# Attention block on one core: the transposition of V moves from beat 6 to beat 5 of each sequence

## The chip, the cores and the metric

The kernel runs on one core of a Trainium2 chip. The metric is the device time of one execution in microseconds (us). Before the change the median of three runs is 1466.25 us (1465.94 to 1467.02); the profiled execution, from which all rows below come, took 1464.45 us, of which 1462.7 us are the span from its first to its last instruction.

## The reference: what is computed

One transformer block with conditioning, for 8 sequences of 512 tokens and 512 features, in float32:

```
cond = silu(c) @ wc.T + bc            # six vectors per sequence: shift, scale, gate, twice
h = ln(x) * (1 + sc1) + sh1
q, k, v = h @ wq.T, h @ wk.T, h @ wv.T    # 16 query heads, 4 key/value heads of 32 features
a = softmax(q k^T / sqrt(32))         # per head 512 x 512
x = x + g1 * ((a v) @ wo.T)
h = ln(x) * (1 + sc2) + sh2
x = x + g2 * (gelu(h @ w1.T + b1) @ w2.T + b2)
```

## The kernel before, in words

The kernel is two parts in a row: attention for all 8 sequences, then the MLP for all 8. The change is in the attention part alone. That part is written out, with no loop on the chip, and all five engines walk through the same list of beats in program order, each engine waiting on semaphores for what it needs.

A sequence has 64 beats (`BEATS`): 4 groups (one for each key/value head) of 16 beats, and in a group 4 key tiles `kt` with 4 query heads `r` each. Beat n of a group has kt = n // 4 and r = n % 4; the text below numbers beats within the group, so (kt 1, r 1) is beat 5. In each beat TensorE does, in this order (function `beat` of `on_tensor`):

1. `scores` (L1146): one product into `key_bank` with 128 keys down and 512 queries across. ScalarE makes exponentials of it (`exp`, L737). There are two `key_bank`s, so a score waits for the exponential two beats back.
2. `rows` (L1133): a product into `row_bank` with the queries down, for the row maxima of the group to come. VectorE reduces it (`row_max`, L894). There are two `row_bank`s, so a row waits for the reduction two rows back. Which row stands in which beat is in `ROW_ITEMS`: one in most beats, two in beat 6 (`TWO_ROWS`), none in beat 10, where the 16 maxima are transposed instead (`turn_max`, L1138), which waits for the last reduction. Beats 11 to 15 begin on the rows of the group after that.
3. at beat 5 (`PV_AT`, `SUM_AT`): the last two tiles of the PV product of the group before (L1155) and the sums of its exponentials (`sums`, L1169), which use 32 columns of the array at a time; at beat 11 the first two tiles of PV of this group.
4. `fill`: the projections and transpositions that `FILL` lists for this beat. `Q3a` to `Q3d` are the quarters of the fourth query projection of this sequence, `T0` to `T3` are transpositions of the next sequence's normalised x (`turn_x`, L1088), `VT` is the transposition of V of this sequence (`turn_v`, L1095: four transposes of 128 x 128).

All fills share two `proj_bank`s in turn. `room` makes a fill wait until the unit two places before it in the order of units has been taken out of its bank. The order is Q3, T0, VT, T1, T2, T3, and so on. So VT waits until VectorE has taken Q3 (`q_low`, L888), T1 until VectorE has taken T0 (`h_low`, L878), and T2 until ScalarE has taken VT.

The other engines take a unit some beats after the beat in which it ended: ScalarE one beat after (`ACT_LAG`: `q_high` L707, `modulate` L688, and `take_vt` L718, which copies V into `v`), two for `h_high` (L694, `COPY_LAG`); VectorE two (`DVE_LAG`: `q_low`) or three (`TURN_LAG`: `h_low` of a T). Q3 and T0 end in beat 3; so VectorE does `q_low` of Q3 in its beat 5, behind that beat's reduction, and `h_low` of T0 in its beat 6, behind that beat's two reductions. Each engine's order within a beat is fixed by its own `beat` function; in VectorE's, reductions come ahead of the takers.

Two sequences are different. The first has no group before it, so beat 5 of its first group has no PV and no sums. The last one uses the table `LAST_FILL` in place of `FILL`; in it the transposition of V stands in beat 6 too.

The functions below stand around the change:

```
L1091  def turn_v(u, v_taken):
L1092      bank = room(u, "VT")
L1093      pe.wait_ge(proj_taken["act"], v_taken)
L1094      for tt in range(TT):
L1095          last = nc.tensor.transpose(bank[...], v_full[...], ident[:, :])
L1096      last.then_inc(proj_ready, 1)
```

Of the kernel before, what the change touches and what calls it, by code (L numbers as in the profile page):

```python
# [39 lines left out]

FILL = {
    (0, 0): ("Q3a", "Q3b", "Q3c", "Q3d T0"),
    (0, 1): ("", "", "VT", ""),
    (0, 2): ("T1", "T2", "", ""),
    (0, 3): ("", "T3", "Ka", ""),
    (1, 0): ("Kb", "", "Kc", "Kd O0abc"),
# [1619 lines left out]
```

## Time and profile before

| what | value |
|---|---|
| median of 3 runs | 1466.25 us (1465.94 to 1467.02) |
| profiled execution | 1464.45 us |
| span of the profiled execution | 1462.7 us |
| busy TensorE, VectorE, ScalarE, GpSimd | 1434.2, 708.5, 708.4, 563.3 us |
| first score of sequences 0, 1, 2 and 7 | 70.89, 146.87, 230.73 and 645.66 us |
| transpositions of V (L1095) | 8, from 80.8 to 655.2 us |

PE is TensorE's product, PEld its weight load, DVE VectorE, ACT ScalarE, POOL GpSimd, SP the engine that issues the DMAs. Products are pipelined and the ends shown for them are modelled: two products whose bars overlap do not run at once at full rate. What PE spends is therefore read from one start to the next.

### The profile page before, as it was taken

The page shows a single profiled execution, that of the slowest core. Times are in us where ns is not written, and L with a number is a line of the kernel's source. Part 1 is how long each engine was busy: PE and PEld are TensorE (multiplying, and loading weights), DVE is VectorE, ACT ScalarE, POOL GpSimd, SP SyncE. Part 2 cuts the span into 40 slices and gives each one's busy share as a digit, 9 for nine tenths or more (in the row PEclk, how much of TensorE's full clock was granted, in tenths as well). Part 3 has the DMA queues.
Part 4 walks back from the last instruction along what each step waited for, and adds up shares of the span by engine and source line. Part 5 has one row for each costly group of instructions (what it writes and reads, how often), then busy time and mean ns, then how long its engine had stood idle before and what let it go on. Part 6 is the DMA issues. An engine that isn't in the chain of part 4 may idle for free.

```text
span 1462.7 us, 19068 instructions
## 1 busy us (share of the span) xinstructions
PE 1434.2 (98%) x7021; PEld 1042.5 (71%) x7021; DVE 708.5 (48%) x1205; ACT 708.4 (48%) x1274; POOL 563.3 (39%) x227
## 2 busy tenths in 40 slices
PE   7899999999999999999999999999999999999998
PEld 5655666666656565655588888888888888888887
DVE  6868777777767787676533321212112121131212
ACT  6376758575666758565634422333233332322321
POOL 1067587677858687675310210111201112012110
PEclk9999999999999999999999999999999999999999
DMA  8232322323232322322352210201102020020100
GB/s 297 71 83 56 98 67 81 107 84 113 77 108 55 97 88 83 114 85 59 123 150 75 79 66 1 93 0 46 47 0 93 0 70 23 0 93 0 65 1 29
DMA packets 68435, 105.15 MB, mean 72 GB/s; under 512 B 10552, under 2 KB 19784, under 8 KB 68368
## 3 DMA queue, kind: packets, MB, share of 16 engines
q1 hardware_dynamic: 68368, 104.27, 23.5%
q8 instruction: 40, 0.66, 0.2%
q14 instruction: 27, 0.22, 0.0%
HBM read 55.44 MB, written 16.81 MB: 49 GB/s over the span
## 4 chain that ended last, share of the span: by engine, by line
PE 91%; DVE 5%; ACT 1%; DMA 1%; SPq 1%; issue 1%; DVEq 0%; ACTq 0%
PE up L1609 24%; PE acc L1621 24%; PE proj_bank L1078 14%; PE key_bank L1146 8%; PE pv_bank L1155 8%; PE row_bank L1133 7%; DVE neg_max L894 3%; PE sum_bank L1169 2%; SPq L486 1%; PE turn L1595 1%; DMA gate_now<-gate_scratch 1%; PE proj_bank L1088 1%; PE key_bank L1189 1%; PE sum_bank L1202 0%; PE turn L1375 0%
## 5 line engine op out<-in xcount | busy, mean ns | idle before, releaser
L894 DVE TENSOR_REDUCE neg_max<-row_bank 128x1 f32<-128x512 f32 x512 | 337.3, 683 | 141.5 <-PE row_bank L1133 137.2
L737 ACT ACTIVATE probs<-key_bank 128x512 f32<-128x512 f32 x512 | 299.8, 597 | 164.2 <-PE key_bank L1146 158.2
L1609 PE MATMUL up<-h,w_t 128*128 128x512 f32 x1536 | 369.9, 390 | 0.0
L1621 PE MATMUL acc<-w_t,hidden 128*128 128x512 f32 x1536 | 369.5, 390 | 0.0
L1621 PEld LDWEIGHTS acc<-w_t,hidden 128*128 128x128 f32 x1536 | 287.8, 188 | 59.4
L1609 PEld LDWEIGHTS up<-h,w_t 128*128 128x128 f32 x1536 | 286.8, 188 | 58.6
L1540 DVE TENSOR_TENSOR hidden<-up,hidden 128x512 fp32r<-128x512 f32 x128 | 88.5, 692 | 482.7 <-ACT hidden L1491 482.7
L1482 ACT ACTIVATE up<-up,bias_cols 128x512 f32<-128x512 f32 x128 | 84.8, 662 | 421.9 <-PE up L1609 421.9
L607 POOL TENSOR_TENSOR probs_sum<-probs_sum,probs 128x2048 f32<-128x2048 f32 x59 | 271.9, 4608 | 14.4 <-ACT probs L737 7.9
L1146 PE MATMUL key_bank<-q_stack,k_stack 98*128 98x512 f32 x512 | 218.9, 431 | 2.7 <-ACT probs L737 2.5
L1133 PE MATMUL row_bank<-k_stack,q_stack 96*128 96x512 f32 x512 | 204.5, 410 | 4.8 <-DVE neg_max L894 4.3
L1453 POOL TENSOR_TENSOR y<-y,resid 128x512 f32<-128x512 f32 x30 | 37.8, 1291 | 366.2 <-DVE y L1549 366.2
L607 POOL TENSOR_TENSOR probs_sum<-probs 128x2048 f32<-128x2048 f32 x31 | 142.5, 4596 | 90.4 <-ACT probs L737 90.4
L1146 PEld LDWEIGHTS key_bank<-q_stack,k_stack 98*128 98x128 f32 x512 | 96.5, 189 | 83.6 <-issue 49.2
L1133 PEld LDWEIGHTS row_bank<-k_stack,q_stack 96*128 96x128 f32 x512 | 97.1, 190 | 40.6 <-DVE neg_max L894 17.8
L1155 PE MATMUL pv_bank<-probs,v 128*32 128x512 f32 x1024 | 123.1, 598 | 0.0
L1078 PE MATMUL proj_bank<-h,wq_t 128*128 128x512 f32 x384 | 110.5, 401 | 0.0
L1078 PE MATMUL proj_bank<-wo_t,attn 128*128 128x512 f32 x336 | 94.1, 395 | 0.0
L1430 POOL TENSOR_TENSOR rstd<-var_eps,neg_half 128x4 f32<-128x4 f32 x7 | 7.1, 1017 | 213.2 <-DVE var_eps L1526 213.2
L1078 PEld LDWEIGHTS proj_bank<-h,wq_t 128*128 128x128 f32 x384 | 72.4, 191 | 21.0 <-issue 5.9
L1491 ACT ACTIVATE hidden<-up 128x512 fp32r<-128x512 f32 x128 | 76.7, 599 | 11.6
L614 POOL TENSOR_TENSOR resid<-resid,gated 128x512 f32<-128x512 f32 x32 | 40.8, 1286 | 100.2 <-DMA resid<-in_x_dram 51.6
(152 smaller groups left out, 1122.7 us busy)
## 6 DMA issues: line engine op xcount, KB each, us to landing
q_stack<-spare SPq DMA_DIRECT2D x384, 64.0 KB, 2.0
xa<-in_x_dram SPq DMA_DIRECT2D x8, 1024.0 KB, 9.6
resid<-in_x_dram SPq DMA_DIRECT2D x8, 1024.0 KB, 7.1
x_scratch<-resid SPq DMA_DIRECT2D x8, 1024.0 KB, 4.5
xa<-x_scratch SPq DMA_DIRECT2D x8, 1024.0 KB, 5.6
spare<-in_L_cond_w_dram SPq DMA_DIRECT2D x32, 256.0 KB, 3.0
resid<-x_scratch SPq DMA_DIRECT2D x8, 1024.0 KB, 6.3
out_dram<-y SPq DMA_DIRECT2D x7, 1024.0 KB, 4.2
```

What stands on the lines that cost most here:

```text
L607: nc.gpsimd.tensor_tensor(probs_sum[:, :, :], first_in[:, :, :], probs[kt][:, :, :], ALU.add).then_inc(added, 1)
L737: nc.scalar.activation(probs[kt][:, r, :], key_bank[r % 2][:, :], ACT.Exp).then_inc(exp_done, 1)
L894: nc.vector.tensor_reduce(out=neg_max[:, g % 2, i:i + 1], in_=row_bank[(g + i) % 2][:, :], op=ALU.max, axis=AX.X, negate=True).then_inc(ro ...
L1078: last = nc.tensor.matmul(bank, lhs(i, kt), rhs(j, kt), start=(kt == 0 and (i, j) == (0, 0)), stop=(kt == KD - 1 and (i, j) == (1, 0)))
L1133: nc.tensor.matmul(row_bank[(g + i) % 2][:, :], q_stack[0:STACK, g, r, qt * P:qt * P + P], k_stack[0:STACK, g, :], start=True, stop=True). ...
L1146: nc.tensor.matmul(key_bank[r % 2][:, :], k_stack[0:SHIFT, g, kt * P:kt * P + P], q_stack[0:SHIFT, g, r, :], start=True, stop=True).then_i ...
L1155: last = nc.tensor.matmul(pv_bank[HD * r:HD * r + HD, :], v[:, kt, g * HD:g * HD + HD], probs[kt][:, r, :], start=(kt == 0), stop=(kt == T ...
L1482: nc.scalar.activation(up[j % 2][:, :], up[j % 2][:, :], ACT.Gelu, bias=bias_cols[:, j:j + 1]).then_inc(gelu_done, 1)
L1491: nc.scalar.activation(hidden[j % 2][0][:, :], up[j % 2][:, :], ACT.Copy).then_inc(hid_hi, 1)
L1540: nc.vector.tensor_tensor(hidden[j % 2][1][:, :], up[j % 2][:, :], as_f32(hidden[j % 2][0][:, :]), ALU.subtract).then_inc(hid_split, 1)
L1609: last = nc.tensor.matmul(up[j % 2][:, :], w1_t[i][:, kt, j * P:j * P + P], h[k][:, kt, :], start=(kt == 0 and n == 0), stop=(kt == KD - 1 ...
L1621: last = nc.tensor.matmul(acc[tt][:, :], hidden[j % 2][i][:, tt * P:tt * P + P], w2_t[k][:, j, :], start=(j == 0 and n == 0), stop=(j == N ...
```

## The change

The token `VT` moves one place to the left in the row of `FILL` for the first group and key tile 1. Before, the four transposes stood in beat 6 behind a score and two rows; now they stand in beat 5, behind one score, one row and, in sequences with one before them, PV and the sums. The order of units over the two `proj_bank`s stays. ScalarE's copy of V follows by one beat: it now stands behind the exponential of beat 6, before it stood behind that of beat 7. `LAST_FILL` is not touched, so 7 of the 8 sequences change.

```diff
 FILL = {
     (0, 0): ("Q3a", "Q3b", "Q3c", "Q3d T0"),
-    (0, 1): ("", "", "VT", ""),
+    (0, 1): ("", "VT", "", ""),
     (0, 2): ("T1", "T2", "", ""),
     (0, 3): ("", "T3", "Ka", ""),
```

## Rows read from the trace of the kernel before

**Rows 1.** The page: busy time of the engines, and TensorE's granted clock by slice.

```profile
PE 1434.2 (98%) x7021; PEld 1042.5 (71%) x7021; DVE 708.5 (48%) x1205; ACT 708.4 (48%) x1274; POOL 563.3 (39%) x227
...
PEclk9999999999999999999999999999999999999999
```

**Rows 2.** The page: shares of the chain that ended last, by engine.

```profile
PE 91%; DVE 5%; ACT 1%; DMA 1%; SPq 1%; issue 1%; DVEq 0%; ACTq 0%
```

**Rows 3.** Timeline of PE, sequence 2, first group, beats 5 to 10; start, length, instruction, idle time.

```profile
236.98 1.92 PE L1155 MATMUL pv_bank<-probs,v 128*32 128x512 f32 x16
238.72 1.04 PE L1169 MATMUL sum_bank<-probs_sum,ones 128*32 128x512 f32 x8
239.69 0.50 PE L1146 MATMUL key_bank<-q_stack,k_stack 98*128 98x512 f32 x1
240.03 0.63 PE L1133 MATMUL row_bank<-k_stack,q_stack 96*128 96x512 f32 x2
240.49 0.60 PE L1095 MATMUL proj_bank<-ident,v_full 128*128 128x128 f32 x4
240.85 0.48 PE L1146 MATMUL key_bank<-q_stack,k_stack 98*128 98x512 f32 x1
241.20 0.50 PE L1133 MATMUL row_bank<-k_stack,q_stack 96*128 96x512 f32 x1
...
241.80 0.49 PE L1133 MATMUL row_bank<-k_stack,q_stack 96*128 96x512 f32 x1
242.40 0.66 PE L1088 MATMUL proj_bank<-ident,xa 128*128 128x128 f32 x4
242.81 0.48 PE L1146 MATMUL key_bank<-q_stack,k_stack 98*128 98x512 f32 x1
243.13 0.40 PE L1133 MATMUL row_bank<-k_stack,q_stack 96*128 96x512 f32 x1
243.37 0.60 PE L1088 MATMUL proj_bank<-ident,xa 128*128 128x128 f32 x4
243.72 0.48 PE L1146 MATMUL key_bank<-q_stack,k_stack 98*128 98x512 f32 x1
244.31 0.28 PE L1138 MATMUL row_bank<-ident,neg_max 128*16 128x128 f32 x1
```

**Rows 4.** Timeline of DVE in the same beats.

```profile
237.83 0.68 DVE L888 SCALAR_TENSOR_TENSOR spare<-proj_bank,spare 128x512 fp32r<-128x512 f32 x1
240.46 1.29 DVE L894 TENSOR_REDUCE neg_max<-row_bank 128x1 f32<-128x512 f32 x2 [1.95 <-PE row_bank L1133]
241.66 0.68 DVE L878 TENSOR_TENSOR h<-proj_bank,h 128x512 fp32r<-128x512 f32 x1
242.26 1.99 DVE L894 TENSOR_REDUCE neg_max<-row_bank 128x1 f32<-128x512 f32 x3
```

**Rows 5.** Timeline of ACT in the same beats.

```profile
241.86 0.59 ACT L718 ACTIVATE v<-proj_bank 128x512 f32<-128x512 f32 x1
```

**Rows 6.** Timeline of PE, sequence 0, first group, beats 5 to 8.

```profile
78.93 0.40 PE L1133 MATMUL row_bank<-k_stack,q_stack 96*128 96x512 f32 x1
...
80.83 0.66 PE L1095 MATMUL proj_bank<-ident,v_full 128*128 128x128 f32 x4
81.25 0.48 PE L1146 MATMUL key_bank<-q_stack,k_stack 98*128 98x512 f32 x1
81.57 0.39 PE L1133 MATMUL row_bank<-k_stack,q_stack 96*128 96x512 f32 x1
```

**Rows 7.** Timeline of DVE, sequence 0, the same beats.

```profile
80.10 0.68 DVE L888 SCALAR_TENSOR_TENSOR spare<-proj_bank,spare 128x512 fp32r<-128x512 f32 x1
80.69 1.28 DVE L894 TENSOR_REDUCE neg_max<-row_bank 128x1 f32<-128x512 f32 x2
```

**Rows 8.** Waits by total in sequence 2 (230 to 314 us): us, times, longest.

```profile
PEld row_bank L1133 <- DVE neg_max L894: 1.3, 5, 0.4
...
PEld sum_bank L1169 <- POOL probs_sum L607: 0.7, 1, 0.7
```

## The prediction

> **What bounds the kernel now.** I read the page first. TensorE is busy for 98% of the span [rows 1], and it makes up 91% of the chain that ended last, VectorE 5% [rows 2]: the reader is to see that the order on TensorE sets the time nearly everywhere, and that the rest is mostly VectorE holding TensorE up. The granted clock is in the top tenth in all 40 slices [rows 1], so no part of the argument needs it. A share over the whole span says nothing of beats 5 to 10, where the change is; so the next views were the timelines of the engines around one transposition of V, in sequence 2 (sequences 1 to 6 have the same fills there) and in sequence 0, which has no PV and no sums in beat 5.
>
> In sequence 2 the stretch reads so. TensorE ends the sums, gives the score of beat 6 at 239.69 and that beat's two rows from 240.03, then VT at 240.49 [rows 3]. VectorE has been idle for 1.95 us, since TensorE was in PV and the sums; it gets the first of these rows at 240.46. From there it goes without a pause worth naming: two reductions, the taking of T0, three reductions, until 242.26 + 1.99 = 244.25 [rows 4]. That is 3.79 us for six instructions. In the same time TensorE waits for it twice. T1 starts 0.60 behind the row ahead of it (241.80 to 242.40), where T2 needs 0.24 (243.13 to 243.37); it waits until VectorE has taken T0, at 241.66 + 0.68 = 242.34. And the transposition of the maxima starts 0.59 behind the score ahead of it (243.72 to 244.31); it waits for the last reduction at 244.25. All in [rows 3, 4].
>
> So from beat 6 to beat 10 it is VectorE's six instructions that set the pace, and what starts them is the first row of beat 6. **The question for any move here is when that row is given.**
>
> **The change, part by part.**
>
> *Removed from beat 6: four transposes.* They take TensorE from 240.49 to 240.85, and the score behind them needs until 241.20 to the next row [rows 3]. Their leaving is worth nothing. The row behind them (beat 7) cannot start before the first reduction of beat 6 has ended, at 240.46 + 0.69 = 241.15 (the pair takes 1.29, and the second stands 0.60 behind the first, half of 240.46 to 241.66, so one lasts 0.69 [rows 4]), and it starts at 241.20 now. TensorE would only wait there longer for the same reduction.
>
> *Added to beat 5: the same four transposes, ahead of the first row of beat 6.* This moves that row. Now it comes 0.34 behind its score (239.69 to 240.03). Afterwards VT takes the score's place behind the sums, and the score and the row follow. The nearest row for "transposes that start on an empty array, then a score, then a row" is T1 in the same beats: 242.40, 242.81, 243.13, so 0.73 from the start of the transposes to the row. The delay of the row is 0.73 - 0.34 = 0.39 us. All in [rows 3].
>
> The bounds. From below: that VT loses none of what the score loses behind the sums. PV's 16 instructions are four batches of four and take 1.74 (236.98 to 238.72), 0.43 each; the sums' eight are two batches and would be through at 238.72 + 0.87 = 239.59, and the score starts at 239.69, 0.10 later. Then the row comes at 239.59 + 0.36 (VT to score, 240.49 to 240.85) + 0.32 (score to row, 242.81 to 243.13) = 240.27, a delay of 0.24. From above: a second such loss of 0.10 between VT and the score: 0.49. I take 0.39, since T1 is the same instructions with nothing in front. A gain is ruled out: the four transposes cost over 0.2 us in any of these and stand ahead of the row. [rows 3]
>
> A rule of the Trainium skill bears on the lower bound. *TensorEngine Tiling (Array Packing)*, section "Key Properties", says that a change of the tiling mode drains the engine. PV and the sums are 128 x 32, scores, rows and transposes 128 x 128, so by that rule VT pays the drain in the score's place and nothing is saved; if the loss hung on something else, the lower bound would be right, and the sum over six sequences is 1.4 in place of 2.3 us.
>
> *What follows the row in sequences 1 to 6.* VectorE's six instructions follow it at the same pace, so the transposition of the maxima comes 0.39 later, and the rest of the group with it: the score of beat 11 stands behind it on the same engine. T1 waits for T0's taking as before, 0.39 later. The wait of VT for Q3's taking costs nothing here, since that is over at 237.83 + 0.68 = 238.51, before the sums end [rows 3, 4]. ScalarE's copy of V moves from 241.86 to about a beat earlier [rows 5]; it frees a bank that T2 needs at 243.37, which it did not wait for. It may push the exponential of beat 7 by a fraction of its 0.6 us; TensorE asks for that one in beat 9. No DMA is issued by the moved step, and nothing on SP or POOL changes place. Six sequences: 6 x 0.39 = 2.34 us (bounds 1.4 and 2.9).
>
> *Sequence 0.* Beat 5 holds only a score and a row, at 78.93, and the first row of beat 6 comes soon after: VectorE reduces it at 80.69, with no idle time before, directly behind Q3's taking at 80.10 [rows 6, 7]. VT must wait for that taking, which ends at 80.78. Now it stands behind the rows of beat 6 and hardly loses by it (80.83). Afterwards it stands ahead of them: TensorE stands still from beat 5's row until 80.83, and behind VT the score and the first row of beat 6 come at 81.25 and 81.57, as they do for beat 7 now [rows 6]. VectorE gets that row 0.43 later (the lag of 240.03 to 240.46 [rows 3, 4]), at 82.00 in place of 80.69. Delay 1.31 us. Queued behind the waiting transposes are one score and two rows; VectorE and ScalarE wait for them. Bounds: 1.25 (transposes, score and row at their closest spacing, 0.36 + 0.32, [rows 3]) and 1.4 (0.10 more, as above).
>
> *Sequence 7* has its own table: nothing.
>
> Sum: 2.34 + 1.31 = 3.65 us, bounds 2.7 and 4.3. The profiled execution's 1462.7 + 3.65 is a span of 1466.35, with the 1.75 around the span 1468.1. The median of the runs is 1.80 above the profiled execution, so on its scale **1469.9 us**.
>
> **Rivals.**
>
> *The delay is given back later in the sequence.* TensorE waits for VectorE five times before rows in sequence 2, 1.3 us by the weight loads, and once for POOL before the sums, 0.7 [rows 8]. If what ends these waits did not move with the row of beat 6, each sequence could take its 0.39 back. For it: the waits are larger than 0.39. Against: VectorE's and ScalarE's instructions are themselves released by TensorE's products, so they move along; POOL's additions start from exponentials. Time: sequences 1 to 6 give nothing, sequence 0 between nothing and 1.31: 1466.3 to 1467.6, within 0.2%.
>
> *TensorE, not VectorE, sets the pace of these beats (the other side).* The place is the border between the sums and the score of beat 6. If VT starts without the 0.10 that the score loses behind the sums, and the row then follows its score as closely as one row follows another (0.23, half of 240.03 to 240.49) in place of 0.34, TensorE saves 0.10 + 0.11 = 0.21 us in each of six sequences, 1.3 us: 1465.0. It decides where TensorE's waits at T1 and at the maxima (0.36 and 0.27 too long) would be gone. Against it: those two waits are in the rows, and VectorE has no idle time between [rows 3, 4].
>
> *The delay grows.* A group that is late by 0.39 finds another wait: POOL's additions, for which the sums wait once in sequence 2 [rows 8], start from an exponential that ScalarE's earlier copy of V pushes back by up to its 0.59 [rows 5]. If the later sums waited for that in each of seven sequences, up to 7 x 0.2 = 1.4 more: 1471.3. Against it: it is one of four sums in the sequence that waits, and it would have to be the first.
>
> **How the numbers follow.** Forecast 0.62, given back 0.20, other side 0.08, grows 0.10. What a measurement of this kernel can tell from no change is about 0.2%, 2.9 us. The forecast is slower by more than that unless its low bound holds: 0.53 of its 0.62, and 0.09 within. Given back is within 0.2%, the other side too but for 0.04; growing is slower. Slower 0.63, same 0.33, faster 0.04. The forecast's own range is 1468.9 to 1470.6. The range from 1467.0 to 1471.4 leaves out the other side, half of what is given back, and a little above.
>
> **What would show it.** In sequence 2 of the changed kernel the first reduction of beat 6 starts about 0.39 later behind the end of the sums, the six instructions of VectorE still take 3.8 us, and the waits at T1 and at the maxima are there or longer. In sequence 0 VT starts about 1.9 us behind beat 5's row and the score of beat 6 stands behind it; sequence 0 is longer by 1.3, sequences 1 to 6 by 0.4 each, sequence 7 by nothing. The prediction is wrong if sequences 1 to 6 are not longer, if TensorE no longer waits at T1, or if the first row of beat 6 comes less than 0.2 later.

## The result and the profile after

The changed kernel takes 1469.38 us (median; 1466.46 to 1473.65) against 1465.93 us of the kernel before (1462.69 to 1467.19), 20 runs each. The ratio is 1.0026 with a 95% interval of 1.0019 to 1.0033: slower, by 3.45 us. The profiled execution of the changed kernel took 1467.40 us, its span is 1465.6 us, at a mean granted clock of 0.998 (before: 0.996).

The page of the changed kernel, busy time and shares of the chain, against [rows 1, 2]; the clock is in the top tenth in all slices, as before:

```profile
PE 1433.5 (98%) x7021; PEld 1041.3 (71%) x7021; DVE 708.8 (48%) x1205; ACT 709.2 (48%) x1274; POOL 563.5 (38%) x227
...
PE 89%; DVE 5%; SPq 2%; DMA 1%; ACT 1%; POOL 1%; issue 1%; DVEq 0%; ACTq 0%; POOLq 0%
```

The instructions are the same in number and the busy times within 1.2 us. What was lost is time in which TensorE gave nothing, and the page does not show where. The timeline of TensorE in sequence 2, first group, from the sums on, does:

```profile
238.63 1.04 PE L1169 MATMUL sum_bank<-probs_sum,ones 128*32 128x512 f32 x8
239.60 0.66 PE L1095 MATMUL proj_bank<-ident,v_full 128*128 128x128 f32 x4
240.02 0.48 PE L1146 MATMUL key_bank<-q_stack,k_stack 98*128 98x512 f32 x1
240.33 0.64 PE L1133 MATMUL row_bank<-k_stack,q_stack 96*128 96x512 f32 x2
240.81 0.40 PE L1146 MATMUL key_bank<-q_stack,k_stack 98*128 98x512 f32 x1
241.52 0.50 PE L1133 MATMUL row_bank<-k_stack,q_stack 96*128 96x512 f32 x1 [0.31 <-DVE neg_max L894]
...
242.12 0.50 PE L1133 MATMUL row_bank<-k_stack,q_stack 96*128 96x512 f32 x1
242.71 0.66 PE L1088 MATMUL proj_bank<-ident,xa 128*128 128x128 f32 x4
...
244.04 0.48 PE L1146 MATMUL key_bank<-q_stack,k_stack 98*128 98x512 f32 x1
244.63 0.28 PE L1138 MATMUL row_bank<-ident,neg_max 128*16 128x128 f32 x1
```

Read it beside [rows 3]. From the sums to the first row of beat 6 it was 1.31 us (238.72 to 240.03) and is 1.70 (238.63 to 240.33): 0.39 more. Where the four transposes stood, TensorE now stands still: the row at 241.52 waits for the first reduction. T1 starts 0.59 behind the row ahead of it and the maxima 0.59 behind the score ahead of them, as before (0.60 and 0.59). VectorE in the same beats, against [rows 4]:

```profile
240.77 1.29 DVE L894 TENSOR_REDUCE neg_max<-row_bank 128x1 f32<-128x512 f32 x2 [2.35 <-PE row_bank L1133]
241.98 0.68 DVE L878 TENSOR_TENSOR h<-proj_bank,h 128x512 fp32r<-128x512 f32 x1
242.58 2.00 DVE L894 TENSOR_REDUCE neg_max<-row_bank 128x1 f32<-128x512 f32 x3
```

The idle time ahead of the six instructions has grown from 1.95 to 2.35 us; the six take 3.81 (240.77 to 244.58), before 3.79. The whole group moved by that idle time. ScalarE's copy of V comes a beat earlier, at 241.03, and the exponential of beat 7 stands behind it:

```profile
241.03 0.59 ACT L718 ACTIVATE v<-proj_bank 128x512 f32<-128x512 f32 x1
241.50 0.60 ACT L737 ACTIVATE probs<-key_bank 128x512 f32<-128x512 f32 x1
```

Sequence 0, where beat 5 has no PV and no sums, TensorE against [rows 6]:

```profile
77.63 0.39 PE L1133 MATMUL row_bank<-k_stack,q_stack 96*128 96x512 f32 x1
79.54 0.66 PE L1095 MATMUL proj_bank<-ident,v_full 128*128 128x128 f32 x4 [1.52 <-DVE spare L888]
79.95 0.48 PE L1146 MATMUL key_bank<-q_stack,k_stack 98*128 98x512 f32 x1
80.27 0.64 PE L1133 MATMUL row_bank<-k_stack,q_stack 96*128 96x512 f32 x2
```

The bracket is the new wait: VT stands 1.91 us behind the row of beat 5 until VectorE has taken Q3, and score and rows of beat 6 stand behind VT. VectorE, which reduced without a pause here [rows 7], now sits idle 1.22 us:

```profile
78.80 0.68 DVE L888 SCALAR_TENSOR_TENSOR spare<-proj_bank,spare 128x512 fp32r<-128x512 f32 x1
80.70 1.29 DVE L894 TENSOR_REDUCE neg_max<-row_bank 128x1 f32<-128x512 f32 x2 [1.22 <-PE row_bank L1133]
```

The waits of sequence 2, against [rows 8] (total us, times, longest): those for VectorE grew, the one for POOL shrank.

```profile
PEld row_bank L1133 <- DVE neg_max L894: 1.8, 5, 0.8
...
PEld sum_bank L1169 <- POOL probs_sum L607: 0.4, 1, 0.4
```

One number sums this up for every kernel below: the **stretch**, from the start of the score of beat 5 to that of beat 11 in the first group (in sequence 2 of the changed kernel 236.34 to 244.67). Before it is 5.87 us in sequence 0, 7.92 to 7.95 in 1 to 6, 7.55 in 7. After: 7.20, 8.31 to 8.33, 7.55. That is 1.33 + 6 x 0.40 + 0 = 3.7 us.

The two spans differ by less, 2.9 us. The rest, from the lengths of all beats (a beat lasts from its score to the next one; here they are counted over the sequence, 0 to 63): the start of sequence 0 ran at a lower clock in the profiled execution of before (last part), which cost that one 1.5 us; the first score came 0.3 us later after the change; and beat 25, whose row waits for VectorE, and beat 37 (the sums wait for POOL) vary. Beat 25 went from 2.11 to 1.28 us in sequence 1, but from 1.21 to 1.89 in sequence 5. There the changed kernel's VectorE has this row:

```profile
514.76 0.69 DVE L944 TENSOR_TENSOR gated<-proj_bank,gate_now 128x512 f32<-128x512 f32 x1 [0.58 <-DMA gate_now<-gate_scratch]
```

It waits for a DMA to land, which in the profiled execution of before it did not. The additions that beat 37 waits for start from another landing, in the same sequence:

```profile
517.56 1.30 POOL L614 TENSOR_TENSOR resid<-resid,gated 128x512 f32<-128x512 f32 x1 [10.03 <-DMA resid<-in_x_dram]
```

Over the profiled executions of all 13 kernels, in sequences 1 to 6, beat 25 lies anywhere from 1.20 to 2.11 us and beat 37 from 3.27 to 3.69, mostly above the least in sequences 1 and 5. Outside these, the stretch and the first beats of sequence 0, no beat differs by over 0.08 us. So whole sequences are compared below only where these two beats agree, in sequences 2, 3, 4 and 6.

### The profile page after: what moved, and what is told of

It reads as the page before. It is cut to its first block, busy times and chain, and to the rows that moved or that the text cites. A ratio compares the mean times of both kernels' runs of the same rounds, so it can differ in the third digit from the quotient of the medians.

```text
span 1465.6 us, 19068 instructions
## 1 busy us (share of the span) xinstructions
PE 1433.5 (98%) x7021; PEld 1041.3 (71%) x7021; DVE 708.8 (48%) x1205; ACT 709.2 (48%) x1274; POOL 563.5 (38%) x227
## 4 chain that ended last, share of the span: by engine, by line
PE 89%; DVE 5%; SPq 2%; DMA 1%; ACT 1%; POOL 1%; issue 1%; DVEq 0%; ACTq 0%; POOLq 0%
PE up L1609 24%; PE acc L1621 24%; PE proj_bank L1078 13%; PE key_bank L1146 8%; PE pv_bank L1155 7%; PE row_bank L1133 7%; DVE neg_max L894 3%; PE sum_bank L1169 2%; SPq L486 2%; DMA gate_now<-gate_scratch 1%; POOL probs_sum L607 1%; PE turn L1595 1%; PE proj_bank L1088 1%; PE key_bank L1189 1%; PE turn L1375 0%
```

## The experiments

Times are medians; ratios are to the kernel before on the same chip (medians 1466.23 us beside e1, e2, e5 and e6, 1465.75 beside e3, e9, e10 and e11, 1465.76 beside e12 and e13, 1466.81 beside e14). Runs of one kernel spread by several us, and they go with their mean granted clock: a line fitted to the 254 runs whose clock is on record, with one slope for all kernels and a level for each, falls by 0.92 us for each 0.001 of mean clock (standard error 0.05). The last column is each kernel's distance from before at equal clock, with its standard error; the column of stretches has the median of sequences 1 to 6.

| kernel | stretch, seq 0 / 1 to 6 | median us | ratio, 95% | at equal clock |
|---|---|---|---|---|
| before | 5.87 / 7.92 | | | |
| changed | 7.20 / 8.32 | 1469.38 | 1.0026 [1.0019, 1.0033] | +3.7 ± 0.3 |
| e1_seq0_back | 5.88 / 8.32 | 1467.60 | 1.0016 [1.0005, 1.0026] | +2.7 ± 0.4 |
| e2_seq0_only | 7.19 / 7.92 | 1465.89 | 0.9998 [0.9990, 1.0007] | +1.7 ± 0.4 |
| e5_short_beat6 | 5.41 / 7.55 | 1464.05 | 0.9983 [0.9975, 0.9992] | -0.8 ± 0.4 |
| e6_short_beat5 | 7.65 / 7.30 | 1465.38 | 0.9993 [0.9984, 1.0003] | -0.7 ± 0.3 |
| e10_row_ahead | 5.88 / 7.99 | 1465.21 | 0.9998 [0.9987, 1.0009] | -0.1 ± 0.4 |
| e3_beat7 | 5.88 / 8.46 | 1469.46 | 1.0029 [1.0018, 1.0039] | +3.4 ± 0.4 |
| e11_row_first | 5.88 / 7.69 | 1465.95 | 1.0006 [0.9996, 1.0016] | -0.2 ± 0.3 |
| e9_t0_early_beat5 | 5.87 / 8.00 | 1466.24 | 1.0005 [0.9994, 1.0017] | +0.3 ± 0.3 |
| e12_row_first_log | 5.88 / 7.68 | 1466.87 | 1.0009 [1.0000, 1.0017] | +1.7 ± 0.4 |
| e13_log_only | 5.87 / 7.93 | 1468.18 | 1.0017 [1.0007, 1.0027] | +3.5 ± 0.4 |
| e14_first_group | 5.89 / 7.69 | 1464.45 | 0.9981 [0.9972, 0.9991] | -1.7 ± 0.4 |

**The two terms of the sum apart: e1 and e2.** A table for sequence 0 alone; in e1 on top of the change, in e2 on top of the kernel before.

```diff
+FIRST_FILL = {**FILL, (0, 1): ("", "", "VT", "")}      # e1;  e2: ("", "VT", "", "")
...
-    ... (FILL if has_next else LAST_FILL)[divmod(slot, TT)][r].split()]
+    ... (FIRST_FILL if not has_last else FILL if has_next else LAST_FILL)[divmod(slot, TT)][r].split()]
```

> The changed kernel with the transposition of V put back to beat 6 in sequence 0 alone. Theory (VT pushes back the first row of beat 6, which VectorE's six instructions follow; in sequence 0 it also waits for Q3's taking): from the score of beat 5 to that of beat 11, sequences 1 to 6 take 8.3 us as in the changed kernel (7.9 before), sequence 0 goes back from 7.2 to 5.9; time 2.5 us above the kernel before, 1.3 below the changed one. Rival (the delay of each sequence is given back later): sequences 1 to 6 as long as before, time within 0.5 us of the kernel before.

> The kernel before with the transposition of V moved to beat 5 in sequence 0 alone. Theory: only sequence 0 changes, from 5.9 to 7.2 us between the scores of beats 5 and 11; time 1.3 us above the kernel before. Rival (given back): beats 5 to 11 longer but sequence 0 as a whole not, time unchanged. Rival (sequence 0's standstill lets the clock fall): more than 1.3, with a lower granted clock in the profile.

The stretches part as forecast: e1 keeps 0.40 in each of six sequences and loses nothing in sequence 0, e2 the reverse, 1.32. The time of e1 says the same, +2.7 ± 0.4 at equal clock for 6 x 0.40 = 2.4. The median of e2 alone would have misled: it is no slower than before, but its runs had a mean clock of 0.9973 against 0.9955, and at equal clock it is +1.7 ± 0.4 for 1.32. Why its clock was higher is not shown.

**Is the row's time the cause? e10.** On top of e1, only the first row of beat 6 is given between the sums and VT.

```diff
+                early = has_last and has_next
...
-                for row in rows_in(b, n, has_next):
+                for row in rows_in(b, n, has_next)[1 if early and n == 6 else 0:]:
...
+                if early and n == 5:
+                    rows(*rows_in(b, 6, has_next)[0])
```

> VT stays directly behind the sums in beat 5 of sequences 1 to 6 (sequence 0 as before), but TensorE gives the first row of beat 6 between the sums and VT. Theory (what counts is when that row is given, since VectorE's six instructions follow it): the loss goes with VT where it is; beats 5 to 11 of sequences 1 to 6 take 7.9 us or up to 0.2 less, in place of 8.3; time within 1 us of the kernel before. Rival (VT behind the sums costs TensorE a drain and an open weight load of its own): still 8.2 or more.

TensorE and VectorE of e10, sequence 2:

```profile
239.85 1.04 PE L1170 MATMUL sum_bank<-probs_sum,ones 128*32 128x512 f32 x8
240.82 0.50 PE L1134 MATMUL row_bank<-k_stack,q_stack 96*128 96x512 f32 x1
241.15 0.60 PE L1096 MATMUL proj_bank<-ident,v_full 128*128 128x128 f32 x4
241.51 0.47 PE L1147 MATMUL key_bank<-q_stack,k_stack 98*128 98x512 f32 x1
241.82 0.39 PE L1134 MATMUL row_bank<-k_stack,q_stack 96*128 96x512 f32 x1
```

```profile
241.35 0.69 DVE L895 TENSOR_REDUCE neg_max<-row_bank 128x1 f32<-128x512 f32 x1 [1.72 <-PE row_bank L1134]
242.25 0.69 DVE L895 TENSOR_REDUCE neg_max<-row_bank 128x1 f32<-128x512 f32 x1 [0.21 <-PE row_bank L1134]
```

VT is still in beat 5, and 0.33 of e1's 0.40 us is gone. Behind the start of the sums the first reduction comes at 1.50 us, where before it was 1.74 (238.72 to 240.46), a gain of 0.24; the second follows 0.90 behind it in place of 0.60, since its row now stands behind VT and the score. That makes +0.06 of the measured +0.07. ScalarE can't be what gave the time back: its exponential of beat 6 starts 2.17 us behind the start of the sums in e10, later than in the changed kernel (1.90). The cause is which product stands ahead of the row, not the place of VT as such.

**Does VectorE set the pace? e5 and e6.** The reductions of beats 6 to 9 of the first group read a quarter of their columns; in e5 with VT where it was, in e6 with VT in beat 5.

```diff
-            def row_max(b, g, i):
+            def row_max(b, g, i, columns=N):
...
-in_=row_bank[(g + i) % 2][:, :]
+in_=row_bank[(g + i) % 2][:, 0:columns]
...
-                        row_max(*row)
+                        row_max(*row, columns=N // 4 if 6 <= n <= 9 else N)
```

> VT in beat 6 as before, but VectorE's row reductions of beats 6 to 9 of the first group read 128 of the 512 columns, so that the maxima of five rows are taken over a part of the keys; all else is computed. Theory: VectorE's six instructions shrink from 3.8 to some 2.2 us, TensorE's waits at T1 (0.36) and at the transposition of the maxima (0.27) go, beats 5 to 11 of sequences 1 to 6 fall from 7.9 to some 7.2 us; time 4 to 5 us below the kernel before. Rival (TensorE or ScalarE sets the pace there): beats 5 to 11 fall by under 0.2.

> The same short reductions with VT in beat 5. Theory: with VectorE no longer the pace, the place of VT costs nothing in sequences 1 to 6: beats 5 to 11 within 0.1 us of those of the short kernel with VT in beat 6; sequence 0 still loses 1.2 or so by the wait for Q3's taking. Rival (VT behind the sums costs TensorE itself something, a drain or a weight load in the open): still 0.3 to 0.4 longer in each of the six sequences.

In e5 VectorE no longer paces: it waits for TensorE twice within the six. VectorE, then TensorE:

```profile
240.64 0.29 DVE L894 TENSOR_REDUCE neg_max<-row_bank 128x1 f32<-128x128 f32 x1 [0.18 <-PE row_bank L1133]
241.54 0.29 DVE L894 TENSOR_REDUCE neg_max<-row_bank 128x1 f32<-128x128 f32 x1 [0.61 <-PE row_bank L1133]
```

```profile
242.54 0.50 PE L1146 MATMUL key_bank<-q_stack,k_stack 98*128 98x512 f32 x1 [0.25 <-ACT probs L737]
```

But the stretch fell by only 0.37 (7.2 us was expected, it is 7.55), and the forecast of 4 to 5 us was missed: the last line shown is the score of beat 11, and its bracket names ScalarE. Waits for ScalarE make beat 10 longer (0.62 to 0.85) and beat 12 again (0.57 to 0.85). Behind VectorE, ScalarE is the next that TensorE waits for; sequences 2, 3, 4 and 6 are no shorter as a whole (82.94 to 82.97, before 82.91 to 83.02).

And e6 went another way than its theory and its rival: with the same short reductions VT in beat 5 is *better* than in beat 6, 7.30 against 7.55, and the same four sequences take 82.68 to 82.72 against 82.94 to 82.97. ScalarE of e5, the exponential of beat 7; then ScalarE of e6, the copy of V and the exponentials of beats 7 and 8:

```profile
239.94 0.60 ACT L737 ACTIVATE probs<-key_bank 128x512 f32<-128x512 f32 x1 [0.54 <-PE key_bank L1146]
```

```profile
242.01 0.59 ACT L718 ACTIVATE v<-proj_bank 128x512 f32<-128x512 f32 x1
242.49 1.09 ACT L737 ACTIVATE probs<-key_bank 128x512 f32<-128x512 f32 x2
```

In e5 ScalarE stands idle for 0.54 us ahead of the exponential of beat 7 and copies V behind it. In e6 it copies V in that time, and the exponentials follow without a pause: from the exponential of beat 6 to that of beat 9 ScalarE takes 2.41 us in place of 3.06, and it begins 0.39 later behind the sums. That makes 0.26 us where the stretch is shorter by 0.25, and the score of beat 11 waits for ScalarE no more (beat 10 takes 0.36 in place of 0.85). So with short reductions the change gains 0.25 us a sequence on ScalarE. With full reductions VectorE is later than ScalarE, and no such gain is to be seen.

**A beat later in place of a beat sooner: e3.**

```diff
-    (0, 1): ("", "", "VT", ""),
+    (0, 1): ("", "", "", "VT"),
```

> VT one beat later than before, in beat 7, in sequences 0 to 6. Theory: it stands behind all rows that VectorE is behind with and runs while TensorE would wait for T0's taking; beats 5 to 11 stay at 7.9 us, time within 0.7 us of the kernel before. Rival (the four transposes cost their 0.4 wherever they don't stand in beat 6): 8.2 to 8.3, time 2 to 3 us above.

My expectation of 7.9 us missed, and so did the rival's 8.2 to 8.3: the stretch is 8.46 and the kernel slower by 3.4, though the row of beat 6 is as early as before. TensorE, then ScalarE, sequence 2:

```profile
243.04 0.40 PE L1133 MATMUL row_bank<-k_stack,q_stack 96*128 96x512 f32 x1
244.04 0.66 PE L1088 MATMUL proj_bank<-ident,xa 128*128 128x128 f32 x4 [0.59 <-ACT v L718]
```

```profile
242.90 0.59 ACT L751 ACTIVATE inverse<-sum_bank 128x512 f32<-128x512 f32 x1
243.38 0.60 ACT L718 ACTIVATE v<-proj_bank 128x512 f32<-128x512 f32 x1
```

T2 needs the bank that V's copy frees, and a beat later that copy falls behind the logarithm. T2 starts 1.00 behind the row ahead of it in place of 0.24. VT is bounded on both sides: sooner it holds up VectorE's first row, later ScalarE's copy holds up T2.

**T0 taken earlier: e9.** VT in beat 5 in sequences 1 to 6, and VectorE takes T0 in beat 5, behind Q3.

```diff
-                    if name[0] == "T":
+                    if name[0] == "T" and not (name == "T0" and has_last and has_next):
...
+                for name in ended(n - 2, has_last, has_next):
+                    if name == "T0" and has_last and has_next:
+                        h_low(b + 1, 0, u)
```

> VT in beat 5 of sequences 1 to 6 (sequence 0 as before), and in these VectorE takes T0 in its beat 5, while TensorE is in PV and the sums, in place of beat 6. Theory: VectorE has five instructions in place of six behind the first row of beat 6, T1 no longer waits for the taking of T0; beats 5 to 11 fall from 8.3 to some 7.7 us, and with ScalarE's copy of V out of the way of its exponentials the sequences keep it: 0.2 to 0.3 us a sequence under the kernel before, time 1 to 2 us below. Rival (ScalarE sets the pace, VectorE only seems to): 8.0 or more and no gain over a sequence.

8.00 where 7.7 was forecast. VectorE of e9, sequence 2, then TensorE at T1:

```profile
239.55 2.57 DVE L895 TENSOR_REDUCE neg_max<-row_bank 128x1 f32<-128x512 f32 x4
242.34 0.69 DVE L895 TENSOR_REDUCE neg_max<-row_bank 128x1 f32<-128x512 f32 x1 [0.22 <-PE row_bank L1137]
```

```profile
240.90 0.50 PE L1137 MATMUL row_bank<-k_stack,q_stack 96*128 96x512 f32 x1
241.23 0.27 PE L1092 MATMUL proj_bank<-ident,xa 128*128 128x128 f32 x1
```

Taking T0 out of the chain gave 0.32 of its 0.68, as the last reduction now waits 0.22 for its row. T1 stands 0.33 behind the row ahead of it and waits no more; the maxima still stand 0.59 behind their score. So of the two waits that the prediction's rival of the other side wanted gone, one instruction fewer on VectorE removes one. The 8.00 is also the number that this expectation gave its own rival, and no sequence became shorter than before (sequences 2, 3, 4 and 6: 83.03 to 83.17). But ScalarE does not set the pace in this stretch: in sequence 2 it sits idle 0.26 us ahead of the exponential of beat 8, and the score of beat 11 stands behind the maxima, which wait for VectorE.

**The other way: the row sooner. e11, e12, e13, e14.** On the kernel before, beat 6's first row is given ahead of that beat's score; the beats are counted over the whole sequence, so this is in the first group alone.

```diff
+                if n == 6:
+                    rows(*rows_in(b, n, has_next)[0])
...
-                for row in rows_in(b, n, has_next):
+                for row in rows_in(b, n, has_next)[n == 6:]:
```

> VT in beat 6 as before, but in beat 6 of every group TensorE gives the first row ahead of the score. Theory: VectorE begins 0.3 us sooner, beats 5 to 11 of the first group of sequences 1 to 6 fall from 7.9 to 7.6; of that ScalarE may take back most in beats 10 to 13, as it did with the short reductions; other groups, which TensorE bounds, unchanged. Time 0 to 2 us below the kernel before. Rival (score first matters to ScalarE): exponentials late by 0.2 in every group, time above.

(The expectation speaks of every group; the edit reaches the first one.) The stretch falls by 0.23 to 7.69, where 0.3 was forecast: the row comes sooner, and the stretch is shorter. The time does not follow (-0.2 ± 0.3): beat 12 is 0.17 longer. There TensorE's score waits for an exponential, and ScalarE has its logarithm of the sums where it was. So the logarithm was moved up two beats, with the row (e12) and alone (e13):

```diff
-LN_AT = (2, 0)
+LN_AT = (1, 2)
```

> An attempt at a version better than both: VT in beat 6 as before, the first row of beat 6 ahead of the score in every group, and ScalarE's logarithm of the sums moved from beat 8 to beat 6 of each group, into the time in which ScalarE waits for scores. Theory (VectorE's start sets beats 6 to 10, and ScalarE's backlog took the gain back in beat 12): beats 5 to 11 of sequences 1 to 6 at 7.7 us and beat 12 back at 0.57, so each of these sequences 0.2 to 0.4 us below the kernel before; time 1 to 3 us below. Rival (the early logarithm delays exponentials of other groups that TensorE waits for): no gain or above.

> The kernel before with ScalarE's logarithm moved to beat 6 of each group alone. Theory (VectorE sets the pace of these beats): beats 5 to 11 of sequences 1 to 6 stay at 7.9 us, time within 0.7 us of the kernel before. Rival (ScalarE sets it): beats 5 to 11 change by 0.2 or more.

Beat 12 came back to 0.58 in e12, and the stretches came out as forecast (7.68 and 7.93). But both kernels are slower, where e12 was to gain and e13 to stay: the logarithm moves in all four groups, and in the last one ScalarE also normalises the tiles of a later sequence. Beat 57 takes 1.64 to 1.66 in e12 and 1.62 to 1.65 in e13 in seven sequences, before 1.16: some 7 x 0.47 = 3.3 of e13's +3.5 ± 0.4. ScalarE of e13 there, sequence 2, and the score that waits:

```profile
305.04 0.59 ACT L751 ACTIVATE inverse<-sum_bank 128x512 f32<-128x512 f32 x1
...
305.75 0.82 ACT L679 ACTIVATE xa<-xa,shift_col,rstd 128x512 f32<-128x512 f32 x1
```

```profile
308.77 0.50 PE L1146 MATMUL key_bank<-q_stack,k_stack 98*128 98x512 f32 x1 [0.25 <-ACT probs L737]
```

So e14 gives the row of beat 6 ahead of its score, as e11 does, and moves the logarithm in the first group only:

```diff
-                if prev and (kt, r) == LN_AT:
+                if prev and (kt, r) == ((1, 2) if g == 0 else LN_AT):
```

> VT in beat 6 as before; in the first group alone TensorE gives the first row of beat 6 ahead of the score and ScalarE takes the logarithm in beat 6. Theory (the early logarithm removed the wait of beat 12 in the first group, and cost 0.48 us only in the last group, where ScalarE also normalises): beats 5 to 11 of sequences 1 to 6 at 7.7 us, beat 12 of the first group at 0.56, the last group as before; sequences 2 to 6 at 82.7 to 82.8 us in place of 83.0, time 1 to 2 us below the kernel before. Rival (what is won in the first group is lost at waits that hang on DMA landings): sequences at 83.0 or more, no gain.

TensorE, then VectorE of e14, sequence 2:

```profile
239.72 1.04 PE L1169 MATMUL sum_bank<-probs_sum,ones 128*32 128x512 f32 x8
240.69 0.50 PE L1133 MATMUL row_bank<-k_stack,q_stack 96*128 96x512 f32 x1
```

```profile
241.22 1.29 DVE L894 TENSOR_REDUCE neg_max<-row_bank 128x1 f32<-128x512 f32 x2 [1.72 <-PE row_bank L1133]
243.03 2.00 DVE L894 TENSOR_REDUCE neg_max<-row_bank 128x1 f32<-128x512 f32 x3
```

VectorE's idle time is 1.72 in place of 1.95, and this time the gain is kept, as forecast: beat 12 takes 0.57 us, and sequences 2, 3, 4 and 6 take 82.70 to 82.74, before 82.91 to 83.02. The stretch of sequence 7 fell too, from 7.55 to 7.25. At 0.9981 [0.9972, 0.9991] e14 is faster than the kernel before, by 2.4 us of the median and 1.7 ± 0.4 at equal clock.

## Why the prediction was right, point by point

*What starts the pace.* It said that the question is when the first row of beat 6 is given. e10 and e11 move that row alone, and the stretch follows each time. Against the kernel before it is +0.40 with VT ahead of the row, +0.07 when the row goes ahead of VT, and -0.23 when it goes ahead of its score.

*Four transposes leave beat 6 at no gain.* In their place the row of beat 7, at 241.52, waits for the first reduction; its bracket shows the wait.

*0.39 from T1's spacing.* The row came 0.39 later, and VT to row took 0.73, as T1's in [rows 3]. The lower bound, that VT would be spared what the score loses behind the sums, is out: sums to VT is 0.97 us (238.63 to 239.60), sums to score was 0.97 (238.72 to 239.69). The rule of the Trainium skill (*TensorEngine Tiling (Array Packing)*, "Key Properties"), that a change of the tiling mode drains the engine, agrees with this: what follows the sums pays the same, whichever product it is. e10 adds the row, 0.97 too. That it is a drain, and not another cost that any product behind the sums pays, is not shown.

*2.34 in sequences 1 to 6.* Measured 6 x 0.40 = 2.4 by the stretch, and e1's +2.7 ± 0.4 by time. Beats 5 to 7 hold all of it but 0.01 us a sequence.

*1.31 in sequence 0.* Measured 1.33; VT stood 1.91 us behind beat 5's row where about 1.9 was said, and e2 shows it alone. In sequence 7 nothing moved.

*The median.* It rose by 3.45 us where 3.65 was forecast. A fit as close as that is partly luck, since the runs of the changed kernel alone spread over 7 us; the stretches, 3.7 us in all, are the better test.

*The rivals.* The delay is not given back: no beat behind the stretch is shorter but for 25 and 37, which vary from execution to execution. The other side would have needed TensorE as the bound; T1 and the maxima still stand 0.59 behind the product ahead of them. Its price left out sequence 0, which loses its 1.3 whichever engine sets the pace in the others (e2): its sum would have been 1466.3, not 1465.0. The delay does not grow either: the wait for POOL at the sums of sequence 2 went from 0.7 to 0.4.

*What it did not see.* It called ScalarE's copy of V, a beat earlier, free; with short reductions it is a gain of 0.25 us a sequence (e6 against e5). That the same gain lies hidden behind VectorE with full ones is argued, not shown. It took the sequence as VectorE's alone, while ScalarE is next by less than 0.4 us (the 0.37 of e5). That is why e5 and e11 gave less than forecast; e12 lost its gain on ScalarE in the last group. And it read from the 40 slices that no part of the argument needs the clock. A slice is 37 us long and hides a short stretch at the lower clock, such as the one at the start of sequence 0 (last part). The rows used do not lie in it, but the times of the runs are scattered by such stretches.

*Left open.* The changed kernel's runs spread wider (1466.5 to 1473.7, mean clock 0.992 to 0.999) than the 20 of before (1462.7 to 1467.2). Whether the new standstill in sequence 0 lowers the clock more often was not settled: one profile, that of e6, shows a low clock right behind it, those of the changed kernel and of e2 do not. And the waits in beats 25 and 37 differ by up to 0.9 us between the profiled executions; that DMA landings cause it is shown for sequence 5 of the changed kernel alone.

## What to carry to other kernels

When work is moved on an engine that is busy nearly all of the time (here 98%), look first for the product that starts another engine's chain: a fill moved ahead of it delays the whole chain, though the busy engine's total stays the same, and the room that it leaves behind turns into a wait. A wait of the busy engine is no slack while the engine it waits for goes without gaps. And before a gain is claimed, name the engine that is next in line and by how much: here it was ScalarE, within 0.4 us. The version that was faster (e14) had to move a step on each: the row on TensorE, so that VectorE begins sooner, and the logarithm on ScalarE.

## What the runs showed of the hardware

The time of a run goes with its mean granted clock, 0.92 us for each 0.001, over a range of 0.992 to 1.000; the runs of e2 had a mean clock 0.0018 higher than those of before, which is 1.7 us by that line. The low stretches are short and lie in different places. The first beats of sequence 0 in the kernel before (columns: stretch, length, busy time and count of PE, PEld, DVE, ACT, POOL, then granted clock, DMA share and GB/s), then in the changed one:

```profile
70.90:76.60 5.70, 5.32 (x16) 3.99 (x16) 3.20 (x6) 3.52 (x7) 0.00 (x0) 0.70 0.29 74
```

```profile
71.10:75.80 4.70, 4.34 (x19) 3.30 (x19) 3.46 (x6) 3.63 (x8) 0.00 (x0) 1.00 0.29 72
```

Between the levels of 1.2 and 2.4 GHz, 0.70 is a stretch of which a good half ran at the lower one; beats 0 to 2 took 5.7 us there and 4.2 in the other. In the profiled execution of e14 two such stretches lie elsewhere:

```profile
115.00:122.00 7.00, 6.69 (x31) 2.40 (x24) 2.65 (x5) 2.85 (x6) 1.43 (x1) 0.78 0.19 48
...
715.00:722.00 7.00, 5.79 (x25) 1.61 (x29) 6.27 (x7) 4.96 (x11) 0.00 (x0) 0.76 0.54 176
```

Beat 37 of its sequence 0 took 5.81 us where it takes 3.46 in the kernel before, and beat 59 of sequence 7 took 3.91 where it takes 2.29: 4.0 us. A third stretch follows right behind (722 to 726 us, granted clock 0.57), and the part behind the last score is 1.7 us longer than before. That is why its span (1466.5 us) is longer than that of before while its median is shorter.

In e6 beats 8 and 9 of sequence 0, behind the standstill, took 1.56 us each, where those of e5 take about 0.9, at a granted 0.60:

```profile
82.50:86.50 4.00, 4.00 (x16) 3.19 (x16) 1.36 (x4) 2.66 (x6) 3.21 (x1) 0.60 0.00 0
```

This is why e6's stretch in sequence 0 is long, and such stretches are why a change of 2 us was read from stretches of the trace and at equal clock, rather than from a median.
